# Longer fills between the gathers, a wait right behind each, and ten tiles of the last batch summed by ScalarE and VectorE

**Trace summary.** One profiled execution on the slowest core, in us unless ns is written; L12 is line 12 of the kernel. 1 busy time (PEld: TensorE's weight loads), 2 busy tenths in 40 slices (PEclk: granted clock), 3 DMA queues, 4 the chain that ended last, 5 costly groups with the idle time before them and its releaser, 6 DMA issues.

```text
span 13159.2 us, 99111 instructions
## 1 busy us (share of the span) xinstructions
PE 4857.9 (37%) x25608; PEld 2487.5 (19%) x25608; DVE 6240.5 (47%) x22280; ACT 2405.4 (18%) x3237; POOL 9910.6 (75%) x16484
## 2 busy tenths in 40 slices
PE   6788247714820477014820477014810000110000
PEld 3343114212310142013310242012410000000000
DVE  4546775686674345086683345086682000182000
ACT  3244013401400134011400134011400000000000
POOL 0000578888788788888788788888888888888887
PEclk8789568856855688556955688556855555555555
DMA  2102021201200212001200212001200000000000
GB/s 41 32 8 28 10 43 25 33 19 22 37 15 14 46 25 33 13 20 26 33 14 14 46 25 33 14 19 30 29 14 14 16 12 12 16 17 14 12 12 14
DMA packets 439186, 296.87 MB, mean 23 GB/s; under 512 B 190700, under 2 KB 400044, under 8 KB 438380
## 3 DMA queue, kind: packets, MB, share of 16 engines
q1 hardware_dynamic: 175032, 154.61, 7.2%
q0 software_dynamic: 262144, 134.74, 6.1%
q10 hardware_dynamic: 1440, 1.18, 0.0%
HBM read 204.96 MB, written 6.72 MB: 16 GB/s over the span
## 4 chain that ended last, share of the span: by engine, by line
POOL 74%; issue 12%; PE 7%; DMA 4%; DVE 3%; ACT 1%; SPq 0%; ACTq 0%; POOLq 0%; DVEq 0%
POOL got L179 59%; POOL nudge L187 7%; POOL got L213 4%; POOL got L207 4%; DMA got<-in_L_ffn_expert_v,expert 3%; PE ps L1393 1%; PE ps L1376 1%; PE ps L1341 1%; DVE a_part L1495 1%; PE ps L477 0%; PE ps L590 0%; POOL merged L221 0%; PE ps L602 0%; ACT a_ex L1442 0%; PE ps L753 0%
## 5 line engine op out<-in xcount | busy, mean ns | idle before, releaser
L179 POOL DMA_INDIRECT got<-in_L_ffn_expert_v,expert x8192 | 7928.0, 968 | 3188.5 <-issue 1547.3
L1763 PE MATMUL ps<-ident,merged 128*128 128x128 f32 x128 | 37.8, 412 | 5051.9 <-POOL merged L221 3893.8
L1790 DVE BATCH_NORM_STATS2 p_stats<-p_proj 128x6 f32<-128x256 f32 x64 | 22.1, 413 | 3934.5 <-ACT p_proj L1781 3934.5
L1495 DVE TENSOR_REDUCE a_part<-ps 128x1 f32<-128x512 f32 (+3 forms) x2304 | 1365.8, 640 | 322.1 <-PE ps L1341 316.1
L1442 ACT ACTIVATE a_ex<-ps 128x1024 f32<-128x1024 f32 (+2 forms) x1408 | 1317.9, 964 | 905.6 <-PE ps L1376 634.6
L1341 PE MATMUL ps<-a_ka,a_qa 96*128 96x512 bf16 (+11 forms) x3584 | 1000.2, 363 | 279.5 <-DMA a_ka<-a_parts 188.5
L1763 PEld LDWEIGHTS ps<-ident,merged 128*128 128x128 f32 x128 | 21.3, 201 | 5072.0 <-POOL merged L221 3484.5
L187 POOL MEMSET nudge<- 128x1 f32 x7612 | 916.9, 120 | 3.7
L1376 PE MATMUL ps<-a_qa,a_ka 99*128 99x512 bf16 (+12 forms) x3584 | 856.3, 330 | 54.7 <-DMA a_qa<-a_mt 42.4
L1774 ACT ACTIVATE p_mT<-ps 128x256 f32<-128x256 f32 x64 | 24.5, 383 | 4004.7 <-PE ps L1763 4003.9
L1393 PE MATMUL ps<-a_ex,a_va 128*32 128x512 f32 (+3 forms) x5632 | 718.8, 583 | 59.9 <-ACT a_ex L1442 59.5
(11 more groups left out here) (319 smaller groups left out, 10149.7 us busy)
## 6 DMA issues: line engine op xcount, KB each, us to landing
got<-in_L_ffn_expert_v,expert POOLq DMA_INDIRECT x8192
a_qa<-a_parts SPq DMA_DIRECT2D x288, 128.0 KB, 7.5
a_ka<-a_parts SPq DMA_DIRECT2D x288, 128.0 KB, 9.2
e_w<-in_L_ffn_W SPq DMA_DIRECT2D x64, 128.0 KB
e_w<-in_L_ffn_W SPq DMA_DIRECT2D x8, 1024.0 KB
p_wi<-in_L_ffn_W_inT SPq DMA_DIRECT2D x12, 256.0 KB
p_wo<-in_L_ffn_W_outT SPq DMA_DIRECT2D x12, 256.0 KB
x<-in_L_attn_x SPq DMA_DIRECT2D x2, 1024.0 KB
```

The costliest lines, as they stand in the source:

```text
L179: pool.indirect_dma_start(self.got[slot][:, j, :], None, self.a["L3_ffn_expert_v"], bass.IndirectOffsetOnAxis(self.expert[:, i, col:col + ...
L1495: dve.tensor_reduce(dst, bank, AX.X, ALU.max).then_inc(s["freed"], 1)
```

**Old kernel.**

| what | value |
|---|---|
| median of 3 runs | 13125.39 us (13119.42 to 13126.1) |
| profiled execution, its time | 13161.17 us |
| profiled execution, its span | 13159.2 us |
| GpSimd busy | 9910.6 us (75%) |
| gathers (`L179`) | 8192, mean 968 ns |
| fills (`L187`) | 7612 of 128x1, mean 120 ns |
| weighting and sums (`L207`, `L213`, `L221`) | 640, busy 1093.1 us in all |
| VectorE busy | 6240.5 us (47%) |
| ScalarE busy | 2405.4 us (18%) |

**Reference program.**

```python
top_scores, top_pos = jax.lax.top_k(prod_s_flat, K)                  # K = 16, per token and head
top_expert_idx = jnp.take_along_axis(prod_i_flat, top_pos, axis=-1)
top_weights = jax.nn.softmax(top_scores, axis=-1)
sel_v = expert_v[top_expert_idx]                                     # expert_v: 16384 rows of 32 floats
activation = jax.nn.sigmoid(jnp.einsum('bthd,d->bth', h, u_shared))[..., None]
weighted_v = jnp.einsum('bthk,bthkd->bthd', top_weights, sel_v)
expert_out = activation * weighted_v
proj = expert_out.reshape(B, T, Dm) @ W_out.T
out = layernorm(proj) * ln_w + ln_b                                  # and x = x + 0.5 * out
```

**Modification.** The nudge tile grows from 1 to 33 floats in each partition (4 to 132 bytes). All 33 are filled up to the last batch, and 1 in it. GpSimd waits for each fill right behind it, and no longer just before the next fill. Ten of the 16 tiles of the last batch (tiles 0 to 5 of its first pass, 4 to 7 of its second) are no longer summed by GpSimd: a stage `merge_rows` lets ScalarE multiply each of the 64 fetched rows of a group by its weight, one instruction for each row, and VectorE sum them with one reduction. The gathers that had a step of the sum behind them have a fill there instead. The last finish and the last store are split into seven tiles and one. The ring of tables has 9 places instead of 10.

```diff
-RING = 10
+RING = 9
+PAUSE = 33
...
+AHEAD = 6
+LATER = 4
+APART = ({T * (2 * B - 2) + t for t in range(AHEAD)} | {T * (2 * B - 1) + t for t in range(LATER, T)})
...
-        self.nudge = sb("nudge", [P, 1])
+        self.nudge = sb("nudge", [P, PAUSE])
...
-            if behind and j in STEPS:
+            if behind and j in STEPS and (n - 1) // GPT not in APART:
                 self.weigh(pool, n - 1, STEPS.index(j))
             else:
-                if self.nudges:
-                    pool.wait_ge(s["nudged"], self.nudges)
-                pool.memset(self.nudge[:, :], 0.0).then_inc(s["nudged"], 1)
+                pool.memset(self.nudge[:, 0:PAUSE if n < GPT * T * (2 * B - 2) else 1], 0.0).then_inc(s["nudged"], 1)
                 self.nudges += 1
+                pool.wait_ge(s["nudged"], self.nudges)
...
+def merge_rows(k, layer, tiles):
+    s = k.sem
+    groups = [n for t in tiles for n in range(GPT * (T * layer + t), GPT * (T * layer + t + 1))]
+    block = k.block
+    @block.scalar
+    def _(act):
+        for n in groups:
+            i, part, rows = n // GPT, n % GPT, k.got[n % SLOTS]
+            assert i in APART
+            if part == 0:
+                act.wait_ge(s["weights_done"], i + 1)
+            for pair in range(RG * (n + 1) // 2 - FLYING, RG * (n + 1) // 2):
+                k.landed(act, pair)
+            for j in range(RG):
+                h, kk = HG * part + j // KP, j % KP
+                last = act.activation(rows[:, j, :], rows[:, j, :], ACT.Copy, scale=k.wt[:, i % RING, h, kk:kk + 1])
+            last.then_inc(s["weighted"], 1)
+    @block.vector
+    def _(dve):
+        dve.wait_ge(s["rows_used"], groups[0])
+        for m, n in enumerate(groups):
+            t, part, rows = n // GPT % T, n % GPT, k.got[n % SLOTS]
+            dve.wait_ge(s["weighted"], m + 1)
+            d0 = HD * HG * part
+            dve.tensor_reduce(k.merged[:, layer % 2, t, d0:d0 + HD * HG].rearrange("p (h d) -> p h d", d=HD),
+                              rows[:, :, :].rearrange("p (h k) d -> p h d k", k=KP), AX.X, ALU.add).then_inc(s["rows_used"], 1)
+    k.end_stage()
...
+                else:
+                    merge_rows(k, 2 * b, range(AHEAD))
                 finish_experts(k, 2 * b, range(AHEAD))
...
-            finish_experts(k, 2 * B - 1, everything)
-            store_batch(k, out, B - 1)
+            merge_rows(k, 2 * B - 1, range(LATER, T - 1))
+            finish_experts(k, 2 * B - 1, range(T - 1))
+            store_batch(k, out, B - 1, range(T - 1))
+            merge_rows(k, 2 * B - 1, range(T - 1, T))
+            finish_experts(k, 2 * B - 1, range(T - 1, T))
+            store_batch(k, out, B - 1, range(T - 1, T))
```

More of the change, by code:

```diff
@@ L219, in weigh @@
                 pool.wait_ge(s["layers_read"], self.read_after[layer - 2])
+            if n and (n - 1) // GPT in APART:
+                pool.wait_ge(s["rows_used"], n)
             d0 = HD * HG * part
@@ L300, in load_batch, with store_batch @@
     k.end_stage()
-def store_batch(k, out, b):
+def store_batch(k, out, b, tiles=range(T)):
     s, block = k.sem, k.block
@@ L308, in _ @@
     def _(sp):
-        sp.dma_start(out[b].rearrange("(t p) n -> p t n", p=P), k.xp[:, :, :]).then_inc(s["stored"], 16)
+        t0, t1 = tiles[0], tiles[-1] + 1
+        sp.dma_start(out[b].rearrange("(t p) n -> p t n", p=P)[:, t0:t1, :], k.xp[:, t0:t1, :]).then_inc(s["stored"], 16)
         sp.wait_ge(s["stored"], 16)
@@ L1583, in _ @@
             for step in range(len(STEPS)):
-                k.weigh(pool, g1 - 1, step, True)
+                if (g1 - 1) // GPT not in APART:
+                    k.weigh(pool, g1 - 1, step, True)
         @block.tensor
@@ L1842 @@
 LATE = (expert_ffn, lora_ffn, lambda k: attention(k, 2), lora_ffn)
-AHEAD = 6
 def layers(k, stages):
```

**Estimate beforehand.** From 1.7 ms on GpSimd's 8192 gathers, issued one after another, set the time. 13125 - 152 (freed sum steps) + 28 (waits on fills) gave about 13,000 us, range 12,830 to 13,200 us.

**After the run.** The edit cost 5.6% of the run time.

The changed kernel takes 13860.27 us in the median of 8 runs (13852.92 to 13866.41), against 13126.03 us (13119.42 to 13139.38) before. The ratio is 1.0559, with a 95% interval of 1.0547 to 1.0570: 5.6% slower, 734 us.

The account below looks back on a forecast made before the run.

Parts of the forecast that it names:

- the length of the gap behind the wait: Between gathers on GpSimd: 0.13, 0.06 and 0.12 us make 0.31 us; 0.005 us added on some 5600 fills, 28 us.
- The longer fill: Fill of 33 floats between gathers on GpSimd: estimated at 0.13 us, no gain seen beyond perhaps some stretched gathers.
- the ring of 9: Ring of tables: nine places only delay table writes that have a pass of slack; no time added.
- The strongest way to the other side: Wait behind each fill on GpSimd stops preparing the next gather: 0.06 us on about 7700 fills, 460 us, 13,433 us; chance 0.19.
- The sums on other engines: Last batch, ten tiles: twenty groups freed of GpSimd's sum steps, one at the very end, 19 x 8 = 152 us saved.
- the end of the kernel: Last group costs some 6 us more than GpSimd's sum; finishing one tile instead of eight gives as much back.

**Why the prediction was wrong.**

The prediction said 13,000 us, 1% faster; measured were 13,860 us, 5.6% slower.

- **The main cause is the wait for the fill right behind it, which is still open when GpSimd reaches it, behind 7702 of the 8192 gathers.** With that wait put back to its old place and everything else of the change kept, the kernel took 12,997 us (ratio 0.9902). With that wait as the only change to the kernel before, it took 13,833 us (ratio 1.0539). With as many waits in the same place, each for the fill before the one just issued, whose end is long past, it took 13,156 us (ratio 1.0004).

- **The step that failed is the length of the gap behind the wait.** The prediction added 0.13 us for the fill, 0.06 us until a waiting step starts, and 0.12 us that had passed between a fill's end and the next gather in one row of before, and came to the old gap of 0.31 us. But in that row the gather did not wait for the fill, so its 0.12 us says only how much of the gather's preparation (the time that GpSimd needs from one gather to the next, whatever it consists of) was left when the fill ended. Measured behind the open wait were 0.27 us from the fill's end to the gather, with fills of either length, where the prediction had 0.18 us: 0.06 us until the wait is over, and 0.21 us of preparation. The gap grew from 0.305 to 0.385 us with a fill of 1 float. With fills of 257 floats and the wait at its old place, the gather started 0.16 us behind the end of a fill of 0.33 us, so about 0.14 us of the preparation (0.305 - 0.16) had run under the fill. Behind an open wait 0.27 us of the 0.305 us stand after the fill.

- **The longer fill is free without the wait, and paid with it.** The prediction found it hidden under the preparation. That was right for the fill: alone (with the ring of 9) it left the gap at 0.305 us and added 18 us, ratio 1.0014 (1.0004 to 1.0023). But a fill that is waited for has nothing beside it that runs: its extra 0.03 us then stands in the gap, which was 0.414 us behind 5709 fills of 33 floats, some 170 us in all.

- **A second cost was not foreseen.** At every 110th gather GpSimd pauses, in the kernel before as well: in 67 places the gap behind a fill was 0.39 us longer than usual, 27 us in all. With the open wait it was 1.52 us longer at the same gathers, 100 us in all, so that some 73 us came on top. With as many waits, none of them open, it was 0.35 us. So the open wait uncovers more of a pause that is there anyway. What the pause is stays open. Loading of code does not fit it well: with the wait alone GpSimd's program has some 4000 more instructions, and the packets of one of the two queues that carry instructions went up from 366 to 398, but the pauses stayed at the same gathers. They follow the count of gathers, not that of instructions.

- **The strongest way to the other side was named and sized too small.** The prediction gave 0.06 us for each fill, 460 us in all, and 13,433 us. It was 0.080 us, the fill's length on top up to the last batch, and the pauses: 5709 x 0.109 + 1993 x 0.080 = 781 us in the gaps, and 72 us more in the pauses than without the open wait. The changed kernel with and without the open wait differed by 863 us. That this way got a chance of only 0.19 rested on one row's residue of 0.12 us, taken for a constant.

- **The sums on other engines gave what was predicted.** 152 us were predicted for the ten tiles. With the longer fill and the ring of 9 alone the kernel took 13,146 us, with all of the change but the wait 12,997 us, 149 us less. 64 multiplications of ScalarE took 13.7 us (12 predicted) and the reduction of VectorE 3.6 us, inside a group of 80 us or more; the end of the kernel came out even as predicted, at 35.7 us against 35.9 us, though the last group cost 9 us more there and not 6 us. No run isolated the ring of 9; fill and ring together cost those 18 us.

The Trainium skill, page "Perfetto Trace Analysis", section "DMA Instruction — SWDGE (GPSIMD)", says that the sequencer decodes such an instruction and pushes it into a wait queue before its semaphores are satisfied, and is then ready for the next. By that, an open wait which the gather itself carries would leave the decoding hidden. The trace shows no such gain: with the open wait, the gaps in which the gather carries it and those in which it stands as an instruction of its own both had a median of 0.385 us. So what became visible lies behind the satisfied wait in either kind, or the gather is not decoded ahead; the runs don't tell which.

**What to carry to other kernels.**

Before you move a wait towards the thing it waits for, ask what the engine prepared in the meantime: a short instruction beside a long dispatch is free only as long as the dispatch doesn't wait for its end. A residue seen between two instructions that overlap (0.12 us here) is no latency; take the price of a serial hop from rows in which the hop is serial, and if no row has one, give the way to the slower side more room. And before you call a pause new, look for a shorter one at the same place in the trace of before. At 60 us for each 0.008 us, a gap that occurs 7600 times should be measured by itself before it is bundled with a change that gains 150 us.

**What the runs showed of the hardware.**

- A gather on GpSimd started 0.16 us behind the end of a fill of 332 ns that it did not wait for, and 0.27 us behind one that it waited for. Fills of 0.12 and 0.15 us left the gap at 0.305 us. A wait already satisfied cost nothing (ratio 1.0004, 0.9994 to 1.0014), as an instruction of its own or carried by the gather.
- A fill of 128x1, 128x33 and 128x257 floats on GpSimd took 114 to 120, 145 to 150 and 332 ns in the mean.
- GpSimd paused at every 110th gather in all seven traces, at the same gathers whatever the number of instructions. In the median the pause lengthened the gap by 0.39 us in the kernel before, by 1.52 us where GpSimd waited for its own last fill, by 0.35 us where it waited for the fill before that, and by 0.22 us behind fills of 257 floats.
- ScalarE started 64 multiplications of 128x32 floats in 13.66 us, one each 0.21 us, though the record of each lasts 306 ns: they overlap.
